# Edge counting with spans that begin at their own row and steps of five rows, in a graph transformer layer on one core

### What does this kernel compute?

```python
xn = layernorm(x)
x = x + gnn(xn, stack([src, dst])) + mix(xn)          # two GAT layers; q, k, v, features, projection
x = x + ffn(layernorm(x))                             # 32 experts, top 2 of 4 groups, top 2 of 8 in each
# the edges: 20,000 drawn pairs in both directions and a loop per node, sorted by dst: 41,250
_o = argsort(dst, stable=True); src = src[_o]; dst = dst[_o]
# in a GAT layer (the GAT adds one more loop per node)
e = leaky_relu(al_s[src] + al_d[dst], 0.2)
ex = exp(e - segment_max(e, dst)[dst])
alpha = ex / (segment_sum(ex, dst)[dst] + 1e-16)
out = segment_sum(h[src] * alpha[:, :, None], dst)
```

### What was edited?

A step is five rows instead of four. A window's steps begin at the window's own first row, not at a multiple of the step, and the table holds rows instead of step numbers: the start of the second step and the end. Every window has at least two steps; the first stands outside the loop, and its first matmul opens the sum, so the opening matmul with zeros is gone. The closing one has 16 columns instead of 314. The division by five is a multiplication and a shift; `keyT` and `sloT` get ten more columns, filled with values which count nothing. The ring of x rows in the projection has three places instead of four.

```diff
@@ -26,7 +26,7 @@
 CHO = [0, 416, 832]
 EDGES = 41250
 ER = 128
-RB = 4
+RB = 5
 EROWS = 324
 EG = 3
 EGP = EROWS // EG
@@ -50,7 +50,7 @@
 MAXT = (4 * N + NE * (SLOT - 1)) // SLOT + NE // 4
 AHEAD = 3
 MAX_AT = 5
-XR = 4
+XR = 3
 NTAB = MAXT + AHEAD + 1
 SLOPE = 0.2
 PM = 112
@@ -139,7 +139,10 @@
     PE_ROWS = EG * ER
     FULL = EDGES // PE_ROWS
     REST = EDGES - FULL * PE_ROWS
+    DIV_SHIFT = 10
+    DIV = (1 << DIV_SHIFT) // RB + 1
     assert FULL < EGP and EGP * EG == EROWS
+    assert all(n * DIV >> DIV_SHIFT == n // RB for n in range(EROWS + RB))
     with ExitStack() as st:
         xa = sb(nc, st, "xa", [P, NT, D])
         stats = sb(nc, st, "stats", [P, NT, 2, 6])
@@ -273,19 +276,25 @@
                         step(ins)
                 copy(4 + g)
             copy(7)
+            dve.memset(keyT[:, EROWS:EROWS + 2 * RB], -1.0)
+            dve.memset(sloT[:, EROWS:EROWS + 2 * RB], 0.0)
             for j, dest in enumerate((keyT, sloT)):
                 dve.wait_ge(turned, j + 1)
-                dve.tensor_copy(dest[:].rearrange("k (p g) -> k g p", g=EG),
+                dve.tensor_copy(dest[:, 0:EROWS].rearrange("k (p g) -> k g p", g=EG),
                                 T[j][:].rearrange("k (g p) -> k g p", g=EG)).then_inc(copied, 1)
             copy(8)
             dve.wait_ge(span_max, 1)
             step(dve.tensor_scalar(allb[:, 0, :], allb[:, 0, :], -1.0, 1000.0, ALU.mult, ALU.add))
-            step(dve.tensor_scalar(allb[:, 0, :], allb[:, 0, :], float(EROWS - RB), None, ALU.min))
-            step(dve.tensor_scalar(allb[:, 1, :], allb[:, 1, :], float(RB - 1), None, ALU.add))
-            step(dve.scalar_tensor_tensor(allb[:, 1, :], allb[:, 0, :], float(RB), allb[:, 1, :], ALU.add, ALU.max))
-            step(dve.tensor_copy(spi[:], allb[:]))
-            step(dve.tensor_scalar(spans[:], spi[0:1, :, :].rearrange("p e w -> p (e w)"), RB.bit_length() - 1, None,
-                                   ALU.logical_shift_right))
+            step(dve.tensor_scalar(allb[:, 0, :], allb[:, 0, :], float(EROWS - 2 * RB), None, ALU.min))
+            step(dve.tensor_tensor(allb[:, 1, :], allb[:, 1, :], allb[:, 0, :], ALU.subtract))
+            step(dve.tensor_scalar(allb[:, 1, :], allb[:, 1, :], 0.0, float(RB - 1), ALU.max, ALU.add))
+            step(dve.tensor_scalar(spi[:, 0, :], allb[:, 1, :], float(DIV), None, ALU.mult))
+            step(dve.tensor_scalar(spi[:, 1, :], spi[:, 0, :], DIV_SHIFT, None, ALU.logical_shift_right))
+            step(dve.tensor_copy(allb[:, 1, :], spi[:, 1, :]))
+            step(dve.tensor_scalar(allb[:, 1, :], allb[:, 1, :], 2.0, float(RB), ALU.max, ALU.mult))
+            step(dve.tensor_tensor(allb[:, 1, :], allb[:, 1, :], allb[:, 0, :], ALU.add))
+            step(dve.tensor_scalar(allb[:, 0, :], allb[:, 0, :], float(RB), None, ALU.add))
+            step(dve.tensor_copy(spans[:], allb[0:1, :, :].rearrange("p e w -> p (e w)")))
             copy(9)
 
         @block.scalar
@@ -592,9 +601,9 @@
             block = st1.enter_context(nc.Block(no_gpsimd_drain=True))
 
             def span(eng, win):
-                lo = eng.value_load(spans[0:1, win:win + 1], min_val=0, max_val=EROWS // RB - 1)
-                hi = eng.value_load(spans[0:1, NW + win:NW + win + 1], min_val=1, max_val=EROWS // RB)
-                return lo, hi
+                second = eng.value_load(spans[0:1, win:win + 1], min_val=RB, max_val=EROWS - RB)
+                end = eng.value_load(spans[0:1, NW + win:NW + win + 1], min_val=2 * RB, max_val=EROWS + RB - 1)
+                return second, end
 
             @block.sync
             def _(sp):
@@ -631,21 +640,26 @@
 
                     def window(i):
                         win = half * PER * NT + i
-                        lo, hi = span(dve, win)
-                        with dve.Fori(lo, hi) as r:
+                        second, end = span(dve, win)
+
+                        def rows(r):
                             n = dve.snap(turn)
                             s = dve.snap(n & (RING - 1), min_val=0, max_val=RING - 1)
                             dve.wait_ge(used, n)
                             dve.scalar_tensor_tensor(CA[:, bass.ds(s * RB, RB), :],
                                                      ikey[:].unsqueeze(1).to_broadcast([128, RB, 128]),
                                                      off[:, win:win + 1],
-                                                     keyT[:, bass.ds(r * RB, RB)].unsqueeze(2)
+                                                     keyT[:, bass.ds(r, RB)].unsqueeze(2)
                                                      .to_broadcast([128, RB, 128]), ALU.add, ALU.is_equal)
                             for b in range(RB):
                                 last = dve.tensor_scalar(CB[:, bass.ds(s * RB + b, 1), :], islo[:].unsqueeze(1),
-                                                         sloT[:, bass.ds(r * RB + b, 1)], None, ALU.is_equal)
+                                                         sloT[:, bass.ds(r + b, 1)], None, ALU.is_equal)
                             last.then_inc(hot, 1)
                             dve.reg_add(turn, turn, 1)
+
+                        rows(dve.snap(second - RB, min_val=0, max_val=EROWS - 2 * RB))
+                        with dve.Fori(second, end, RB) as r:
+                            rows(r)
 
                     def attention_column(n):
                         k, col = n // (2 * H1), n % (2 * H1)
@@ -768,21 +782,24 @@
                 with pe.register(tag + "count_turn_pe") as count:
                     pe.reg_mov(count, 1)
 
-                    def window(i, lo, hi):
-                        if i >= 1:
-                            pe.wait_ge(s_evac, i)
-                        pe.matmul(S[:], czero[:], islo[:], start=True, stop=False, skip_group_check=True)
-                        with pe.Fori(lo, hi) as _:
+                    def window(i, second, end):
+                        def rows(fresh):
                             n = pe.snap(count)
                             s = pe.snap(n & (RING - 1), min_val=0, max_val=RING - 1)
                             pe.wait_ge(hot, n)
                             for b in range(RB):
                                 last = pe.matmul(S[:], CA[:, bass.ds(s * RB + b, 1), :].rearrange("p o k -> p (o k)"),
                                                  CB[:, bass.ds(s * RB + b, 1), :].rearrange("p o k -> p (o k)"),
-                                                 start=False, stop=False, skip_group_check=True)
+                                                 start=fresh and b == 0, stop=False, skip_group_check=True)
                             last.then_inc(used, 1)
                             pe.reg_add(count, count, 1)
-                        pe.matmul(S[:], czero[:], islo[:], start=False, stop=True, skip_group_check=True
+
+                        if i >= 1:
+                            pe.wait_ge(s_evac, i)
+                        rows(True)
+                        with pe.Fori(second, end, RB) as _:
+                            rows(False)
+                        pe.matmul(S[:, 0:16], czero[:], islo[:, 0:16], start=False, stop=True, skip_group_check=True
                                   ).then_inc(counted, 1)
 
                     gemm(0, 0, q_done, q_evac)
@@ -2499,8 +2516,8 @@
             xnT = st_x.enter_context(nc.sbuf_tensor("xnT", [128, KD, N], F32, side="right"))
             wa = sb(nc, st1, "gnn_wa", [128, KD, 2 * H1])
             with ExitStack() as st2:
-                keyT = sb(nc, st2, "keyT", [128, EROWS])
-                sloT = sb(nc, st2, "sloT", [128, EROWS])
+                keyT = sb(nc, st2, "keyT", [128, EROWS + 2 * RB])
+                sloT = sb(nc, st2, "sloT", [128, EROWS + 2 * RB])
                 spans = sb(nc, st2, "spans", [1, 2 * NW], I32)
                 attn = sb(nc, st2, "attn", [P, NT, D])
                 w_qkv = sb(nc, st2, "mix_w", [128, KD, 3, D // 2])
```

### What does the profiler show before the change?

The page is one execution under the profiler, slowest core; times in us unless marked ns, Lnnn a source line. Parts: engine busy times, 40 slices in busy tenths (PEclk is TensorE's granted clock), DMA queues, the critical chain, the costliest instruction groups (busy, mean ns, idle before and its releaser), DMA issues. The chain is left out here.

```text
span 2156.3 us, 33575 instructions
## 1 busy us (share of the span) xinstructions
PE 2021.0 (94%) x10041; PEld 1479.3 (69%) x10042; DVE 1202.9 (56%) x2661; ACT 448.0 (21%) x822; POOL 183.1 (8%) x179
## 2 busy tenths in 40 slices
PE   4999899999999999799999979988996999999998
PEld 3666566666656888688888845545654777777776
DVE  5766436764375662788888742146765333333343
ACT  2212212122102321122222200003331222222222
POOL 0000000000000000000000000001001233233232
PEclk9999899999999999899999989998996999999999
DMA  7000130002436430743333244333405888898754
GB/s 254 16 16 19 64 123 19 16 16 85 150 111 194 146 117 1 246 152 99 122 97 95 70 159 166 133 112 105 146 29 201 251 244 248 239 293 274 203 128 86
DMA packets 81182, 282.66 MB, mean 131 GB/s; under 512 B 11690, under 2 KB 32226, under 8 KB 71491
## 3 DMA queue, kind: packets, MB, share of 16 engines
q1 hardware_dynamic: 59282, 211.66, 29.6%
q0 software_dynamic: 14848, 56.18, 10.7%
q10 hardware_dynamic: 6960, 13.62, 1.8%
HBM read 217.43 MB, written 63.99 MB: 131 GB/s over the span
## 5 line engine op out<-in xcount | busy, mean ns | idle before, releaser
L1327 PE MATMUL gat_Z<-h,gat_wt 125*125 125x256 f32 (+1 forms) x1600 | 354.9, 380 | 17.8 <-DVE gat_wt L1243 17.8
L1327 PEld LDWEIGHTS gat_Z<-h,gat_wt 125*125 125x125 f32 x1600 | 297.5, 188 | 63.7 <-DVE gat_wt L1243 18.2
L732 PE MATMUL mix_G<-mix_w,xnT 128*125 128x384 f32 x720 | 243.7, 489 | 0.0
L732 PEld LDWEIGHTS mix_G<-mix_w,xnT 128*125 128x125 f32 x720 | 133.6, 190 | 85.4 <-issue 3.1
L2091 PE MATMUL gat_Z<-h,gat_wt 125*125 125x384 f32 (+1 forms) x400 | 135.4, 496 | 13.0 <-DVE gat_wt L1830 13.0
L2331 DVE TENSOR_SCALAR ex_idS<-ex_ids 128x1 int32 x52 | 8.0, 154 | 215.1 <-DMA out_rows<-ex_y,ex_idS 215.1
L639 DVE SCALAR_TENSOR_TENSOR mix_count_A<-count_ikey,count_off,keyT 128x512 f32 x120 | 90.2, 751 | 56.4 <-issue 48.4
L2091 PEld LDWEIGHTS gat_Z<-h,gat_wt 125*125 125x125 f32 x400 | 75.0, 191 | 66.5 <-DVE gat_wt L1830 13.6
L2418 PE MATMUL ex_PH<-ex_xT,w_and_experts 128*128 128x128 f32 x936 | 113.0, 280 | 1.7 <-issue 0.7
L2418 PE MATMUL ex_PH<-ex_xT,ex_w 128*128 128x128 f32 x936 | 111.0, 277 | 1.1 <-issue 0.2
L645 DVE TENSOR_SCALAR mix_count_B<-count_islo,sloT 128x314 f16 x480 | 112.0, 298 | 0.0
(11 more groups left out here) (346 smaller groups left out, 2974.2 us busy)
## 6 DMA issues: line engine op xcount, KB each, us to landing
w_and_experts<-in_L_ffn_W SPq DMA_DIRECT2D x32, 1152.0 KB, 8.1
ex_w<-in_L_ffn_W SPq DMA_DIRECT2D x32, 1152.0 KB, 7.9
gat_cnt<-c_dram SPq DMA_DIRECT2D x50, 546.9 KB
h1T_dram<-gat_oT ACTq DMA_DIRECT2D x40, 250.0 KB
gat2p_hT<-h1T_dram SPq DMA_DIRECT2D x10, 1000.0 KB, 6.5
mix_w<-in_L_mix_qkv_w SPq DMA_DIRECT2D x6, 1152.0 KB, 13.1
ct_dram<-mix_count_out SPq DMA_DIRECT2D x40, 157.0 KB, 2.0
mix_w_slice<-in_L_gnn_W SPq DMA_DIRECT2D x6, 1024.0 KB, 12.1
```

The lines of the kernel that those rows point to most:

```text
L732: last = pe.matmul(G[c][:], xnT[:, k, t * P:(t + 1) * P], w[:, k, c, :], start=(k == 0), stop=(k == KD - 1))
L1327: last = pe.matmul(Z[b][j][:], wt[b][:, s, :], h[0:P, bass.ds(hd, 1), s, j * HC:(j + 1) * HC + j], start=(s == 0), stop=(s == NT - 1))
```

### What were the times without the change?

| | before |
|---|---|
| median of three runs | 2156.93 us (2154.71 to 2158.3) |
| the profiled execution, its span | 2157.98 us, 2156.3 us |
| TensorE matmul busy | 2021.0 us, 94% |
| TensorE weight load busy | 1479.3 us, 69% |
| VectorE busy | 1202.9 us, 56% |
| ScalarE busy | 448.0 us, 21% |
| mean granted TensorE clock | 0.97 |
| first and last one-hot step start at | 54.3 us, 509.1 us |

### What happened to the run time?

The edit saved 1.6% of the run time.

The changed kernel takes 2123.4 us (median of four runs, 2119.35 to 2124.75) against 2156.55 us before (four runs, 2154.71 to 2158.3; the first three of them have the 2156.93 us above as their median): a ratio of 0.9843, 95% interval 0.9826 to 0.986. That is 33 us less. The forecast was 22 us less, with a range that ended at 2124 us.

What follows compares the result with a forecast made beforehand. TensorE was taken to bound the kernel where the change acts. Terms 10.8 + 5.4 + 3 + 5 - 1.3 = 23 us, less 1, took 22 us off 2156.9, so 2135 us; range 2124 to 2146 us.

Steps and rivals of the forecast that it cites:

- What bounds the stage: q, k, v stage: TensorE bounds it, busy all 50 us of both stretches; VectorE has 35 us of work.
- Fewer counting matmuls: Counting windows on TensorE: 400 matmuls instead of 480, the 80 that vanish worth 10.8 us at 0.135 us each.
- The waits around the count: Counting group: 21 us excess where VectorE sets the pace; fewer, larger VectorE steps give back about 5 us.
- Opening and closing matmul: Each window's matmuls with zeros: 40 opening ones dropped, 5.4 us; 40 closing ones cut to 16 columns, 3 us.
- The longer wait for a first step: Start of a window: waiting for a first step of five rows costs 1 us.
- The added steps on the span table: End of normalising stage: about five more small VectorE steps and two small fills cost 1.3 us.
- The ring of three: Projection's x rows: three places should cost nothing, as rows have two tiles of matmuls to arrive in.
- The later stages carry the gain through: Stages after q, k, v: serial behind it, so they should pass the whole gain on.
- The strongest way to the other side: Window starts cost both engines 0.6 us more, 40 windows lose 24 us, giving 2158 us; slower had chance 0.03.

### Why was the prediction wrong?

The direction was right, the size was not: 22 us forecast, 33 us measured, 2123.4 us just below the range of 2124 to 2146.

**What bounds the stage: right.** TensorE is busy for all of 50 us in each of the two stretches looked at, before and after, at the full clock, and VectorE for 35 us before and 30 us after. What left TensorE's queue shortened the stage.

**Fewer counting matmuls, 10.8 us: right.** There are 400 for 480. Ten of them take 1.51 us in the changed kernel, so one is worth (1.51 - 0.30) / 9 = 0.134 us, and 80 of them 10.7 us.

**The waits around the count, 5 us: the step that failed.** The forecast saw that the counting matmuls took 21 us more than their unhindered pace, put all of it down to VectorE's one-hot tiles, from a timeline row of a half's last tile, and gave back 5 us. That row was no sample of the rest. In the ordinary tiles, which are 18 of 20, nearly all first windows had no excess (1.89 us for 14 matmuls), and second windows had some 0.65 us each, with the one-hot tiles ready two microseconds ahead. The cause there was TensorE's own sequencer, the part of the engine that works through branches and register operations and hands the matmuls on. Moving only its table reads out of the second windows brought these from 2.5 us to 1.89 us and put about 1.1 us on the first ones; adding one more pair of reads to the changed kernel brought its second windows from 1.38 us to 2.37 us and the time from 2123.4 to 2142.5 us. These are the sequencer's rows on the matmul's line and on the loop's line in the kernel before (ns: min/median/max):

```profile
L780 PEldq ALU_OP  x600: 32/32/42, 56.0 to 513.4; - x150
L780 PEldq FUSED_REGOPS  x480: 74/74/93, 56.1 to 513.3; - x160
...
L784 PEldq FUSED_REGOPS  x120: 42/42/42, 57.1 to 513.5; - x120
...
L775 PEldq COMPARE_BRANCH  x120: 76/207/244, 57.2 to 513.7; - x120
```

In one step of four rows they add up to 5 x 32 + 4 x 74 + 42 + 207 = 705 ns, more than the 540 ns that its four matmuls take, and there is time between the rows as well. What a step costs the sequencer is read from the distance of its branches, here in the second window at 106.82. The other rows are the copy of the transposed k which the features ahead of that window wait for, and the first table read of the tile's first and of its second window:

```profile
L775 PEldq COMPARE_BRANCH  x3: 76/207/207, 105.9 to 109.1; - x3
...
102.28 0.59 ACT L713 ACTIVATE mix_kT<-mix_TQ 97x500 f32<-97x500 f32 x1
...
L595 PEldq TENSOR_LOAD <-spans x1: 308/308/308, 95.3 to 95.3; - x1
...
L595 PEldq TENSOR_LOAD <-spans x1: 507/507/507, 102.9 to 102.9; - x1
```

Two steps lie between the first branch and the third, so a step takes the sequencer 1.59 us, three times as long as its matmuls. The loop lives on the lead with which the sequencer enters it. The reads of a first window start 4.50 us ahead of its first matmul (95.26 to 99.76), those of a second window only 3.89 us (102.92 to 106.82); from its first read to its last branch the sequencer takes 5.9 and 6.2 us. In all 20 tiles, before and after, the second window's reads start 0.06 us after ScalarE's copy is done: the sequencer had stood at the features' wait for it. In the changed kernel the way from the reads to the last branch of a second window is 4.7 us, as a window has two steps for three, and 3.89 us of lead are enough.

The Trainium skill, "Advanced Engine Details and Errata", section "Control Flow Timing", has about 108 ns for a compare-and-branch; the trace has 207 ns for most of those that go back and 76 ns for those that end the loop, and the measurement decides. The Trainium skill, "Perfetto Trace Analysis", section "Sequencer-only Instruction (DRAIN, etc)", says that the profile shows only the execution of such an instruction and not its wait or its fetch. The trace agrees: 0.70 us of rows in a step that takes 1.59 us.

**The main cause of the outcome** is therefore the steps: two of five rows for three of four. With these alone, and the matmuls with zeros and the loop as they had been, the kernel took 2128.7 us against 2156.0, 27.4 us less. In the 40 windows that run saves 26.8 us (100.4 to 73.6 us). Of these 10.7 us are the 80 matmuls and 11.0 us the excess of the 17 second windows with three steps. Two windows had four steps, as their rows lay across the grid of four, and have two now; beyond their matmuls they saved 3.7 us. In the second one of them the sequencer was late too, not VectorE: all its one-hot tiles are written by 453.07, and its fourth step begins at 455.70.

```profile
452.13 0.93 DVE L645 TENSOR_SCALAR mix_count_B<-count_islo,sloT 128x314 f16 x4
...
455.70 1.07 PE L780 MATMUL mix_count_S<-mix_count_B,mix_count_A 128*128 x4 [0.51 <-issue]
```

Two slow first windows gave 0.5 us. The four windows of the last tiles, the only place where the forecast had seen the wait, went from 16.0 to 15.3 us with 40 counting matmuls in both: 0.7 us for the forecast's 5. Even there VectorE was not alone. The matmuls of one step start 0.25 to 0.29 us apart, each behind its register operations, and not 0.136 us, and the steps are 1.6 us apart, which is the pace of VectorE's steps (1.56 us) and of the sequencer's (1.59 us) alike.

**Opening and closing matmul, 8.4 us: near in the windows, 3.8 us in the time.** Putting both back at 314 columns, first step still outside the loop, gave 2127.2 us, 3.8 us more than the changed kernel, while the windows' sum differs by 10.7 us. Each ordinary window is 1.38 us for 1.62 us, 0.24 us less, but what stands behind the short closing matmul starts sooner than it can run: the transposes behind a first window last 0.48 us to the next matmul for 0.43 us, the features behind a second one 0.94 us for 0.86 us, together 18 x 0.13 = 2.3 us. Another 2.1 us went behind the last window, where TensorE's clock differed. These are the 14 us behind the last window in the changed kernel, with both matmuls put back, and before (the column ahead of the last two is the granted clock):

```profile
475.00:489.00 14.00, 11.34 (x31) 7.49 (x31) 1.03 (x2) 2.59 (x5) 0.00 (x0) 0.52 0.37 124
...
482.00:496.00 14.00, 11.34 (x36) 6.81 (x36) 1.03 (x2) 4.22 (x9) 0.00 (x0) 0.76 0.59 201
...
514.00:528.00 14.00, 11.34 (x41) 6.87 (x40) 1.03 (x2) 5.17 (x10) 0.00 (x0) 0.88 0.59 207
```

From the last window's end to the last matmul of the features of q it took 36.1, 34.0 and 32.7 us. In the changed kernel the clock stood at 0.50, the lower of its two levels, from 475 to 487 us, after TensorE had been busy for 6.4 of the 9 us before. So 3.4 us of the 38 saved in the windows were lost there. These are single executions, no run was made to move the clock, and the 3.8 us are themselves uncertain: single executions of the changed kernel are 5 us apart. On steps of four rows, the new opening and closing with the first step outside the loop were worth 5.3 us in the time and 10.5 us in the windows.

**The longer wait for a first step, 1 us: near.** The counting group's idle time put down to VectorE's tiles is 3.4 us after and 2.8 us before.

**The added steps on the span table, 1.3 us: near.** They take eleven places about 0.2 us apart for six. The stage's first matmul starts at 42.2 us after and 42.1 us before, which hides them by chance: in the three traces with six steps it starts at 40.8 to 42.1 us and in the four with ten or eleven at 42.2 to 42.7 us, about 1 us later.

**The ring of three, nothing: right.** The projection's matmuls run from 524.5 to 607.5 us, 83.0 us, and took 83.3 us with four places.

**The later stages carry the gain through: nearly.** From the last matmul of the features of q to the experts' last matmul it is 1603.7 us after and 1601.5 us before, so 2 us of the 35 are given back, about as much as this part varies among the runs (1600.5 to 1604.1 us).

**The strongest way to the other side** was a window start 0.6 us dearer, from the step outside the loop and the rows off the grid. With the step outside the loop the time was 1.5 us lower, which is within the noise, and first windows with rows off the grid showed no excess.

### What carries over to other kernels?

Where short matmuls run in a loop with counted turns and computed addresses, price a turn twice: by its matmuls (0.54 us here) and by the distance from one branch of the sequencer to the next (1.59 us here); the sequencer's rows alone, 0.70 us, say too little. If the second price is the larger, the loop lives on the lead with which the sequencer enters it: look where its first row behind the last wait stands. Fewer turns are then worth more than the matmuls that go with them. Moving table reads ahead of an earlier window helped the later one and cost the earlier one more. Measure a window from its first matmul to the next group's first, since "busy" bridges the gaps, and do not judge an excess by the one place where a wait has a name.

### What did the runs show of the hardware?

TensorE's sequencer takes 1.59 us for a loop step of four matmuls with computed addresses, and 1.83 us for one of five (with both steps inside the loop), where the matmuls themselves take 0.54 and 0.67 us.

A pair of table reads on that sequencer (TENSOR_LOAD and the register operations behind it) adds up to about 0.91 us by the rows below, from the changed kernel with each second window's pair read twice. It moved the last branch of those windows from 0.82 to 2.12 us behind their first matmul, 1.30 us, and lengthened them by 0.99 us: the changed kernel has some 0.3 us of slack there. The rows are:

```profile
L604 PEldq TENSOR_LOAD <-spans x60: 296/304/565, 54.7 to 491.2; - x60
L604 PEldq FUSED_REGOPS  x60: 146/151/165, 55.3 to 491.6; - x60
...
L605 PEldq TENSOR_LOAD <-spans x60: 294/298/316, 55.6 to 491.8; - x60
L605 PEldq FUSED_REGOPS  x60: 146/156/156, 56.0 to 492.2; - x60
```

And with a closing matmul of 16 columns in place of 314 and no opening one, an ordinary window was 0.24 us shorter, of which the next group took back 0.05 us (transposes) or 0.08 us (features).
